# The w2 block sums of a seven-product matrix multiply: first pair all by VectorE, second pair made early and kept in DRAM

### Which function is being tuned?

```python
x = layernorm(x + attn(x))                       # linear attention, elu+1
w1_q, w2_q = absmean_quant(w1), absmean_quant(w2) # sign(w) * (|w| >= 0.7*mean|w|)
h = gelu(x @ w1_q.T + b1)                        # d_ff = 8192
out = h @ w2_q.T + b2                            # w2 is 2048 x 8192
x = layernorm(x + out)
```

### What does the change do?

- First pair: S1, S6 and S7 are all made by VectorE; GpSimd makes none of them.
- Second pair: in pass one (steps x = 6 to 32) each block is masked into bytes (0, 16 or 32 for -1, 0, 1). GpSimd adds pairs of blocks as int32 words (S6, S7, S1), VectorE makes the two differences on 16-bit words with an offset, ScalarE turns the bytes into fp8, and the results are stored in DRAM (`w2sd`, and `w2qd` for raw blocks and differences). At steps 32 to 35 of the loading queue they are loaded in four groups, ready for use.
- Quad 8 uses seven products; only quads 0 and 1 are classical.
- The A tiles have four slots instead of three; their sums have two slots of their own. z stores and fills of pass one move from ScalarE's queue to SyncE's.

```diff
-CLASSICAL = (0, 1, 8)
+CLASSICAL = (0, 1)
+X_CODE = 6
+STEP = 16.0
+OFFSET = float(0x2020)
...
+        def load_group(q):
+            for k in (2 * q, 2 * q + 1):
+                for i in range(4):
+                    e.wait_ge(cs_signal(k, i), n_cs(k))
+            a = 32 + 8 * q
+            if q < 2:
+                load_raw(1, a, a + 4)
+                load_raw(1, a + 4, a + 8)
+            else:
+                load_raw(1, a, a + 8)
+            e.wait_ge(d_ds[0], 16 * (4 * q + 4))
+            e.wait_ge(d_ds[1], 16 * (2 * q + 2))
+            load_sum(q, r38, (48 + 4 * q) * KB, 0)
+            load_sum(q, rw8, (16 + 4 * q) * KB, 2)
+            load_sum(q, rw8, 4 * q * KB, 1)
...
         for x in range(4, 64):
             load_a(x)
+            if x % 4 == 3 and 1 <= x // 4 <= 8:
+                store_z(x // 4 - 1)
+            if x % 4 == 0 and 2 <= x // 4 <= 9:
+                prefill(x // 4 - 1)
             for r in p_tiles(x - 1):
                 load_w2(r)
...
+            if 32 <= x < 36:
+                load_group(x - 32)
...
+            e.tensor_tensor(dsum_i(j), w2_i(r0 + a), w2_i(r0 + b), ALU.add).then_inc(p_s)
...
-        def sum_s1(pair, k):
+        def sum_raw(k):
...
             e.tensor_tensor(b_s1(k), b_raw(k, 0), b_raw(k, 3), ALU.add, saturate=False).then_inc(v_s)
...
+            e.tensor_tensor(b_s6(k), b_raw(k, 0), b_raw(k, 2), ALU.add, saturate=False).then_inc(v_s)
+            e.tensor_tensor(b_s7(k), b_raw(k, 1), b_raw(k, 3), ALU.add, saturate=False).then_inc(v_s)
...
+        def code_differences(k):
+            r0 = 32 + 4 * k
+            e.wait_ge(p_s, n_d(k, D7))
+            e.scalar_tensor_tensor(w2_h(r0 + 2), w2_h(r0 + 2), OFFSET, w2_h(r0 + 3),
+                                   ALU.add, ALU.subtract).then_inc(v_d)
+            e.scalar_tensor_tensor(w2_h(r0 + 1), w2_h(r0 + 1), OFFSET, w2_h(r0),
+                                   ALU.add, ALU.subtract).then_inc(v_d)
...
+        def codes(x):
+            k, ph = step(x)
+            for r in p_tiles(x):
+                code_w2(r)
+            if not 1 <= k <= 8:
+                return
+            if ph == 0:
+                value_of_sum(k - 1, V6)
+                value_of_sum(k - 1, V7)
+            elif ph == 1:
+                value_of_difference(k - 1, 2)
+                value_of_difference(k - 1, 1)
+            else:
+                value_of_sum(k - 1, V1)
+                value_of_block(k - 1, 0)
+                value_of_block(k - 1, 3)
```

More of the change, by code:

```diff
@@ L12 @@
 I32 = mybir.dt.int32
+U16 = mybir.dt.uint16
 AF = mybir.ActivationFunctionType
@@ L252, in w2_tile, with pm2_u, pm2_i @@
         return w2h[2 * pair + i // 2, 2 * k + i % 2]
[L254 to L258, removed]
+    pm1_u, pm1_i = mbu[:, 8 * KB:10 * KB], mbi[:, 2 * KB:2 * KB + 512]
+    def pm2_u(r):
+        return mcu[:, 8 * KB:10 * KB] if r % 2 == 0 else KV.bitcast(U8).ap()
+    def pm2_i(r):
+        return mci[:, 2 * KB:2 * KB + 512] if r % 2 == 0 else KV.bitcast(I32).ap()
     def w1q_u(k):
@@ L303, in w2_dst_i @@
[L303 to L318, removed]
+        if r < N_PRE:
+            return mbf[:, 0:2048] if r % 2 == 0 else r1f[:, 12288:14336]
@@ new lines, in w2_stage, with w2_at, w2_u @@
+        return maf[:, (r % 2) * 2048:(r % 2 + 1) * 2048]
+    def w2_at(r):
+        if r < N_PRE:
+            return ("rw", 30 * KB) if r % 2 == 0 else ("r1", 56 * KB)
+        if r < 32:
+            return "r3", raw_at(r // 4, r % 4)[1]
+        k, i = r // 4, r % 4
+        if k % 2 == 1:
+            return "mc", 2 * i * KB
+        return "r1", (48, 50, 56, 58)[i] * KB
+    def w2_u(r):
+        base, o = w2_at(r)
+        return {"rw": rwu, "r1": r1u, "r3": r3u, "mc": mcu}[base][:, o:o + 2 * KB]
@@ new lines, in w2_i, with w2_8, w2_h, dsum_u @@
+    def w2_i(r):
+        base, o = w2_at(r)
+        return {"rw": rwi, "r1": r1i, "r3": r3i, "mc": mci}[base][:, o // 4:o // 4 + 512]
+    def w2_8(r):
+        base, o = w2_at(r)
+        return {"rw": rw8, "r1": r18, "r3": r38, "mc": mc8}[base][:, o:o + 2 * KB]
+    def w2_h(r):
+        base, o = w2_at(r)
+        return {"r1": r1h, "mc": mch}[base][:, o // 2:o // 2 + 1024]
+    def dsum_u(j):
+        return r1u[:, (60 + 2 * j) * KB:(62 + 2 * j) * KB]
+    def dsum_i(j):
+        return r1i[:, (15 + j // 2) * KB + (j % 2) * 512:(15 + j // 2) * KB + (j % 2) * 512 + 512]
@@ L320, in a_raw, with dsum_8 @@
+    def dsum_8(j):
+        return r18[:, (60 + 2 * j) * KB:(62 + 2 * j) * KB]
     def a_raw(x):
-        return a_slot(x)[:, 0:4096]
+        return r1[:, (x % 4) * 4096:(x % 4 + 1) * 4096]
     def a_view(x):
@@ L329, in a_25 @@
     def a_25(x):
-        return a_slot(x)[:, 4096:6144]
+        o = 16384 + (x % 2) * 3072
+        return r1[:, o:o + 2048]
     def a_1(x):
-        return a_slot(x)[:, 6144:7168]
+        o = 18432 + (x % 2) * 3072
+        return r1[:, o:o + 1024]
     def zrow(tt):
-        o = 10752 + tt * 2048
+        o = 11264 + tt * 2048
         return r1f[:, o:o + 2048]
@@ L396, in build_nc @@
     d_hs = sems("d_hs", 4)
-    d_ha = sems("d_ha", 3)
-    d_w2f, d_t2 = sems("d_w2f", 4), sems("d_t2_", 4)
-    d_br = sems("d_br", 4)
+    d_ha = sems("d_ha", 4)
+    d_w2f, d_t2 = sems("d_w2f", 4), sems("d_t2_", 2)
+    d_cs, d_ds = sems("d_cs", 8), sems("d_ds", 2)
+    d_br, d_bs = sems("d_br", 4), sems("d_bs", 4)
     d_zp, d_zs, d_out = sem("d_zp"), sem("d_zs"), sem("d_out")
@@ L469, in w2_signal @@
     def w2_signal(r):
-        if r == 28:
-            return d_w2f[1]
-        return d_w2f[r % 2] if r < N_PRE else d_w2f[2 + w2_ma(r) % 2]
+        return d_w2f[r % 2] if r < N_PRE else d_w2f[2 + r % 2]
     def w2_load_no(r):
-        if r == 28:
-            return 16 * (N_PRE // 2 + 1)
-        return 16 * ((r if r < N_PRE else w2_ma(r)) // 2 + 1)
+        return 16 * ((r if r < N_PRE else r - N_PRE) // 2 + 1)
     def n_w1(k):
         return k - 5
[L482 to L486, removed]
     def n_t2(r):
[L489 to L493, removed]
+        return 16 * (r // 2 + 1)
     def n_prod(n):
@@ L527, in n_br, with n_s1, n_s6, n_s7 @@
     def n_br(pair, s):
[L528 to L537, removed]
+        return (48, 32, 16, 16)[s] + pair * (32, 32, 16, 16)[s]
+    def n_s1(k):
+        return 3 * k + 1
+    def n_s6(k):
+        return 3 * k + 2
+    def n_s7(k):
+        return 3 * k + 3
+    def n_s3(k):
+        return 24 + 2 * k + 1
+    def n_s4(k):
+        return 24 + 2 * k + 2
+    D6, D7, D1 = 1, 2, 3
+    def n_d(k, i):
+        return 3 * k + i
+    def n_d3(k):
+        return 2 * k + 1
+    def n_d4(k):
+        return 2 * k + 2
+    V6, V7, V3, V4, V1, V0R, V3R = range(1, 8)
+    def n_cv(k, i):
+        return 7 * k + i
+    def cs_signal(k, i):
+        return d_cs[(k % 2) * 4 + i]
+    def n_cs(k):
+        return 16 * (k // 2 + 1)
+    def step(x):
+        return divmod(x - X_CODE, 3)
     def p_tiles(x):
[L540 to L543, removed]
+        k, ph = step(x)
+        return range(32 + 4 * k + 2 * ph, 34 + 4 * k + 2 * ph) if 0 <= k < 8 and ph < 2 else range(0)
     def sync_program(e):
@@ L603, in load_w2 @@
         def load_w2(r):
-            if r < 28:
+            if r < N_PRE + 2:
                 e.wait_ge(v_w1, 63 + r - N_PRE)
-            elif r == 28:
-                e.wait_ge(v_p2, N_PRE)
-                e.wait_ge(a_n2, N_PRE)
-            else:
-                e.wait_ge(v_p2, r - 2 if r < 31 else r - 1)
-                if r >= 34:
-                    e.wait_ge(a_n2, n_n2(r - 2))
+            else:
+                e.wait_ge(v_p2, r - 1)
+                e.wait_ge(a_n1, r - 1)
             e.dma_start(out=w2_stage(r), in_=w2_tile(r)).then_inc(w2_signal(r), 16)
         def load_raw(pair, a, b):
[L616 to L621, removed]
             k, i = (a % 32) // 4, a % 4
@@ L624, in load_raw, with spilled, load_sum, store_z @@
             n = (b - a) * 2 * KB
-            e.dma_start(out={"r3": r38, "mb": mb8, "r1": r18}[base][:, o:o + n].rearrange("p (r f) -> p r f", f=2048),
+            e.dma_start(out={"r3": r38, "mb": mb8}[base][:, o:o + n].rearrange("p (r f) -> p r f", f=2048),
                         in_=w2qd[a:b].rearrange("r p f -> p r f")).then_inc(d_br[(a % 32) // 8], 16)
+        def spilled(b):
+            for j in range(2):
+                e.wait_ge(d_t2[j], n_t2(b - 2 + j) if (b - 2) % 2 == j else n_t2(b - 1))
+        def load_sum(q, base, o, no):
+            a = 8 * no + 2 * q
+            e.dma_start(out=base[:, o:o + 4 * KB].rearrange("p (r f) -> p r f", f=2048),
+                        in_=w2sd[a:a + 2].rearrange("r p f -> p r f")).then_inc(d_bs[q], 16)
+        def load_group(q):
[13 more added lines that the diff above has]
+            load_sum(q, rw8, 4 * q * KB, 1)
+        def store_z(n):
+            e.wait_ge(v_c, C_BASE[n + 1])
+            for tt in range(2):
+                e.dma_start(out=zs[2 * n + tt, :, 0:1024], in_=zrow(tt)[:, 0:1024]).then_inc(d_zs, 16)
+        def prefill(n):
```

(252 more changed lines are left out.)

117 lines of the change are left out of this document (30 added, 87 removed).

### Where does the old version spend its time?

The page is one execution under the profiler, slowest core; times in us unless marked ns, Lnnn a source line. Parts: engine busy times, 40 slices in busy tenths (PEclk is TensorE's granted clock), DMA queues, the critical chain, the costliest instruction groups (busy, mean ns, idle before and its releaser), DMA issues.

```text
span 2392.8 us, 32340 instructions; the slowest of 8 cores (2378.9 to 2392.8 us)
## 1 busy us (share of the span) xinstructions
PE 2312.9 (97%) x10884; PEld 1052.7 (44%) x10884; DVE 1473.3 (62%) x1704; ACT 951.4 (40%) x1239; POOL 846.2 (35%) x486
## 2 busy tenths in 40 slices
PE   6999999999999999999999999998999989899998
PEld 2444444444444444444444444433344434344443
DVE  2322444454568766666678787479756789854454
ACT  0134577743423566666566666301345410000000
POOL 3000000004435554545467777393322368000000
PEclk9999999999999999999999999989999989999999
DMA  9996887687756987887667776853788865355444
GB/s 170 204 224 194 214 200 194 157 239 245 266 228 187 266 272 264 261 262 261 234 214 240 242 256 211 290 164 123 240 289 298 314 213 174 127 192 193 158 158 141
DMA packets 128480, 525.39 MB, mean 220 GB/s; under 512 B 12480, under 2 KB 45248, under 8 KB 88000
## 3 DMA queue, kind: packets, MB, share of 16 engines
q1 hardware_dynamic: 62800, 356.58, 45.7%
q0 software_dynamic: 19040, 82.85, 14.9%
q10 hardware_dynamic: 46480, 83.90, 10.3%
HBM read 469.80 MB, written 90.70 MB: 234 GB/s over the span
## 4 chain that ended last, share of the span: by engine, by line
PE 77%; DVE 8%; DMA 8%; issue 3%; POOL 3%; ACT 1%; DVEq 0%; SPq 0%; ACTq 0%; POOLq 0%
PE PB L978 30%; PE PB L1118 19%; PE PB L905 9%; PE PB L942 4%; PE PB L879 3%; PE PB L872 3%; PE PB L838 2%; PE PB L969 2%; DMA x1s<-R 2%; DMA R<-xres 1%; DVE R L1401 1%; DMA R<-hd 1%; DVE R L1402 1%; PE PB L1086 1%; POOL R L728 1%
## 5 line engine op out<-in xcount | busy, mean ns | idle before, releaser
L978 PE MATMUL PB<-R,RW 128*128 128x512 bf16 x2400 | 537.6, 379 | 0.0
L1118 PE MATMUL PB<-R 128*128 128x512 fp8e4 x1716 | 406.8, 387 | 17.0 <-DVE R L1382 11.8
L978 PEld LDWEIGHTS PB<-R,RW 128*128 128x128 fp8e4 x2400 | 234.9, 98 | 282.9
L1118 PEld LDWEIGHTS PB<-R 128*128 128x128 bf16 x1716 | 170.4, 100 | 230.6 <-issue 36.6
L760 POOL TENSOR_TENSOR RW<-MC 128x1024 fp8e4<-128x1024 fp8e4 x120 | 253.0, 2141 | 6.5 <-DVE MC L1249 2.3
L905 PE MATMUL PB<-R,MB 128*128 128x512 bf16 x1024 | 231.1, 379 | 0.0
L978 PE MATMUL PB<-R,MC 128*128 128x512 bf16 x960 | 226.8, 379 | 0.0
L1118 PE MATMUL PB<-RW,R 128*128 128x512 fp8e4 x832 | 198.2, 381 | 4.9 <-DVE R L1388 4.9
L1631 ACT ACTIVATE MC<-MA,thr 128x2048 fp8e4<-128x2048 f32 x32 | 64.0, 2001 | 268.2 <-DVE MC L1407 129.9
L905 PEld LDWEIGHTS PB<-R,MB 128*128 128x128 bf16 x1024 | 100.1, 98 | 120.7
L764 POOL TENSOR_TENSOR MC<-MC,MB 128x512 int32<-128x512 int32 x58 | 73.2, 1263 | 213.4 <-DVE MB L1263 213.0
(11 more groups left out here) (170 smaller groups left out, 3405.9 us busy)
## 6 DMA issues: line engine op xcount, KB each, us to landing
MA<-w1h SPq DMA_DIRECT2D x125, 1024.0 KB, 6.7
R<-hd SPq DMA_DIRECT2D x64, 1024.0 KB, 6.8
MB<-w2h SPq DMA_DIRECT2D x108, 512.0 KB, 7.2
MA<-w2h SPq DMA_DIRECT2D x44, 1024.0 KB, 9.3
R<-xb POOLq DMA_DIRECT2D x32, 512.0 KB, 69.3
x1s<-R POOLq DMA_DIRECT2D x16, 1024.0 KB, 6.1
MB<-w2h SPq DMA_DIRECT2D x16, 1024.0 KB, 7.0
hd<-RW ACTq DMA_DIRECT2D x64, 256.0 KB, 5.6
```

The lines of the kernel that those rows point to most:

```text
L978: ins = e.matmul(PB[m_bank(u, i)], w[:, dc * 128:(dc + 1) * 128], x[:, dc * 512:(dc + 1) * 512], start=(dc == 0), stop=(dc == 7))
L1118: ins = e.matmul(PB[z_bank(n, i)], a, w[:, j * 512:(j + 1) * 512], start=(s == 0 and kk + j == 0), stop=(s == 3 and kk + j == 4))
```

### How fast was the old version?

| what | value |
|---|---|
| time, median of 3 runs | 2394.52 us |
| profiled execution, its time | 2394.47 us |
| span of its slowest core | 2392.8 us (cores 2378.9 to 2392.8) |
| TensorE busy | 2312.9 us (97%) |
| VectorE, ScalarE, GpSimd busy | 1473.3, 951.4, 846.2 us |
| DMA moved | 525.39 MB, 220 GB/s |
| chain that ended last: TensorE, VectorE, DMA | 77%, 8%, 8% |
| TensorE idle ahead of line 1118 (seven products) | 17.0 + 4.9 + 9.7 us |
| TensorE idle ahead of line 1086 (classical) | 9.3 + 2.6 us |

### What did the forecast say?

The prediction took TensorE to bound the kernel, losing time to waits in four windows. Its terms, 23 + 9 + 7 - 3 = 36 us saved, gave 2358 us, range 2338 to 2392.

### Did it help?

The kernel now needs 1.0% less time.

The two undisturbed runs took 2367.47 and 2369.32 us, against 2392.36 to 2394.52 us before: ratio 0.9896, 95% interval 0.9867 to 0.9925, or some 25 us saved. (Two of the four runs fell in the chip's slower state, with one die at a lower clock; their 2454.6 and 2535.75 us are left out.) The range of the prediction holds the time; the likeliest case was put 10 us too low. The profiled execution took 2367.47 us, and the span of its slowest core is 2365.9 us.

A forecast was written before the change was run, and what follows sets the result against it.

The forecast's parts named there:

- the likeliest case: Whole kernel: a time of 2358 us, with chance 0.75 for a time within 2%.
- the 36 us that were forecast: Whole kernel: the total saving, 23 + 9 + 7 - 3 us.
- should lose half as much: 9 us: Window from 1640 us: the first pair's sums, on VectorE alone at about 2.3 us each, halve the loss, saving 9 us.
- The start, which waits on loads, stays.: Start of the product: its loss comes from waiting on loads and is not reduced.
- I expect 23 back: Two late windows, second pair's sums: 23 of 29 us lost return; the rest stays with the burst of loads.
- Quad 8, 7 us: Quad 8: seven products drop 32 of 256 matmuls, saving 7 us.
- 3 us for new waits in pass one: Pass one, which takes over the second pair's sums: new waits cost 3 us, taken off the saving.
- The strongest way to the other side: Pass one: ScalarE's lag holds w2 loads, masks and A sums, 1.7 us in each of 27 steps; about 2404 us, no separate chance.

### Why was the prediction right in direction and 10 us too low?

The main cause of the gain is that VectorE and GpSimd no longer make fp8 sums at the same time while TensorE waits for them. Side by side, VectorE's sum of 128x2048 took 5.73 us; alone it takes 2.3 to 2.5 us. Most of the gain, about 16 of 25 us, is the first pair's: with only its sums moved to VectorE, the kernel before went from 2394.61 to 2377.93 us. With the rest of the change alone (second pair made early, quad 8 at seven products, four A slots) it went to 2386.75 us, 7 us.

Point by point, the terms of the 36 us that were forecast (2358 us). Time lost in a stretch is counted by the matmuls missing from it at the pace of 187 in 40 us, which TensorE keeps where nothing holds it:

- First pair's sums, "should lose half as much: 9 us". Too small. The stretch from 1640 us went from 18.4 us lost to 1.1: 17 us. The forecast knew the 2.29 us of a sum without GpSimd but not what follows: side by side the two engines made four sums in 11.7 us (two of each at 5.87 to 5.91 us), and VectorE alone makes four in 9.1 us (2.28 each). One engine does the work faster than the two side by side. TensorE waits for the A sums behind these sums, and those of quad 2 began at 1636.4 us instead of 1653.5.
- "The start, which waits on loads, stays." Wrong by 5 us: 13.7 us lost became 8.6. The first pair's part of the change did it, since with it alone the start lost 7 us. With S6 and S7 given back to GpSimd in the kernel after, TensorE waited 15.3 us for a join of w2 tiles that stands between GpSimd's sums, and the start lost 15 us, so these sums can hold the start. How they held it in the kernel before stays open: there the wait on such a join was 4.3 us, beside 5.0 us on an A load, and after the change 5.7 us, with none on an A load.
- Second pair, "I expect 23 back". The mechanism was right, the size not: 29.4 us lost became 12.9, so 16.5 us came back. The rest was put at 6 us for the burst of loads and measured 12.9; from 1940 to 2020 us, where 14 MB of w2 blocks and sums are loaded, the DMA engines are 0.98 busy. Moving 6 of the 14 MB to a second queue left the time at 2371.22 us and the wait on these loads at 11.3 us, instead of 8.4. The Trainium skill, page "DMA: Bandwidth & Descriptors", section "Issuing engines are not separate DMA queues", says that transfers end up on the same 16 DMA engines whichever engine started them; this run agrees.
- Quad 8, 7 us: 32 matmuls at 4.675 per us are 6.8 us.
- "3 us for new waits in pass one". This term was mis-sized most: it measured 17 us (1.6 us lost before, 18.9 after). TensorE waited 15.2 us on z adds that VectorE could not start, because masks stood ahead of them in its order and waited for w2 loads, with the DMA engines 0.93 busy from 1720 to 1780 us. The forecast looked at busy engines (VectorE 28.87 us of 40) and not at the transfers. That the loads are late because of bytes, and that neither of two other orders helps, is shown by three runs. With these loads issued 12 to 15 us earlier (on the four cores that can be compared) they took 17.7 to 21.6 us to land instead of 12.7 to 14.5, the waits on the z adds from 1700 to 2110 us came to 117 us over the eight cores instead of 100, and the time was 2374.56 us. With the z adds put ahead of the masks, the waits on them fell to 7.3 us, those on quad 8's loads rose to 20.7, and the time was 2376.17 us. With half the bytes of the w2 loads (the right half of each tile left unread), the waits on the z adds fell to 3.0 us and the time to 2354.57 us, 14 us less.
- The strongest way to the other side, ScalarE's lag behind the step, did not come: ScalarE is busy 44.28 us of 60 where TensorE waits, and with the same ScalarE work and half the w2 bytes the waits went.

In sum: 17.3 + 5.1 + 16.5 + 6.8 - 17.3 = 28 us by stretch, against 26.9 between the spans. Two gains were put too low by 13 us together, and two costs too low by 21. That the forecast missed by only 10 us is partly luck, since these errors offset each other. Still open is which transfers of pass one do the harm beside the w2 loads: z rows, A tiles and the 256 KB stores were not taken away one by one.

### What carries over to other kernels?

Two engines that slow each other can be worse than one: compare the pair's time for the whole set of work with one engine's, at its speed with the other at rest. When work is moved into a stretch where all engines have room, read the DMA share there too, and look at what stands behind a load in each engine's order: a mask that waits for a transfer delays everything queued behind it. If moving a load or its user in the order only moves the wait, look for bytes to cut: here that alone brought 14 us.

### What did the runs show of the hardware?

The two engines' fp8 sums take turns. GpSimd's sum takes 3.82 us while VectorE makes only z adds and row statistics, VectorE's 2.28 us while GpSimd rests; side by side each takes about 5.9 us, nearly the 6.1 us of the two in a row. The timeline of the kernel before, GpSimd and VectorE (start, us, instruction):

```profile
1586.01 3.82 POOL L797 TENSOR_TENSOR RW<-R 128x2048 fp8e4<-128x2048 fp8e4 x1
1586.22 0.69 DVE L1414 TENSOR_TENSOR R<-PB,R 128x512 f32<-128x512 f32 x1 [2.76 <-PE PB L1086]
...
1597.36 5.87 POOL L800 TENSOR_TENSOR RW<-R 128x2048 fp8e4<-128x2048 fp8e4 x1
1599.47 5.91 DVE L1395 TENSOR_TENSOR R<-R 128x2048 fp8e4<-128x2048 fp8e4 x1
```

VectorE's z add, with one input from PSUM, took 0.69 us beside GpSimd's sum and did not lengthen it. The Trainium skill, page "SBUF — State Buffer", section "Who interferes with whom", says that a VectorE instruction with two SBUF inputs contends with a GpSimd instruction that reads SBUF, and that the ports which the two share are an exclusive lock; the two sums agree, at 5.87 and 5.91 us.

VectorE's mask, which reads one tile of f32, is held up as well: beside GpSimd's sum one took 4.84 us, where such a mask takes 1.28 us while GpSimd rests, and the sum took 4.80. The kernel before:

```profile
1567.23 4.80 POOL L800 TENSOR_TENSOR RW<-R 128x2048 fp8e4<-128x2048 fp8e4 x1
1568.28 4.84 DVE L1276 TENSOR_SCALAR MC<-MA,thr 128x2048 uint8<-128x2048 f32 x1
```

Loads issued earlier into full DMA engines took longer to land: 12 us earlier on core 0, where their time from issue to landing grew from 11.1 to 21.4 us (median of three) and VectorE's masks began 0.9 and 1.7 us earlier. And a full DMA share is no rate: from 1715 to 1750 us, the slices of 0.9 us in which the DMA engines are 0.9 busy or more moved anything from 131 to 431 GB/s.
